# A two-layer token kernel: five groups of tiles, an early identity, an earlier inversion, register values loaded pair by pair

**Profile.** How to read it: one execution, slowest core, us unless ns; L and a number is a source line. 1 busy time by engine, 2 the same in 40 slices (tenths; PEclk the granted TensorE clock), 3 DMA queues, 4 the chain that set the end, 5 groups by cost and what they waited for, 6 DMA issues and landing times.

```text
span 127.9 us, 2474 instructions
## 1 busy us (share of the span) xinstructions
PE 104.5 (82%) x615; PEld 82.1 (64%) x615; DVE 77.4 (61%) x255; ACT 47.5 (37%) x117; POOL 65.8 (51%) x90
## 2 busy tenths in 40 slices
PE   0199879999999999999983999999999999990000
PEld 0194547987999764546642898988788788880000
DVE  1652547666856879866703476677888842489500
ACT  4049654665444247643721366662222300000000
POOL 7837785017954200003787877167748483066750
PEclk9999999999999999999998699999999999999855
DMA  2804998725699990000387565746745222794230
GB/s 65 272 0 118 326 303 294 288 72 193 186 299 354 384 369 28 0 5 3 119 233 202 168 199 157 238 171 228 261 169 205 82 85 82 259 338 187 83 122 0
DMA packets 13901, 22.87 MB, mean 179 GB/s; under 512 B 2096, under 2 KB 8640, under 8 KB 13888
## 3 DMA queue, kind: packets, MB, share of 16 engines
q1 hardware_dynamic: 10528, 12.22, 27.7%
q0 software_dynamic: 3360, 10.49, 25.9%
HBM read 11.56 MB, written 4.19 MB: 123 GB/s over the span
## 4 chain that ended last, share of the span: by engine, by line
PE 63%; DVE 11%; issue 10%; POOL 9%; POOLq 1%; ACT 1%; DVEq 0%
PE H L579 12%; PE Y L587 12%; PE M L538 10%; PE Y L492 8%; PE H L481 6%; PE H L508 6%; PE T L444 5%; POOL X L351 3%; POOL out L394 2%; DVE X L1118 2%; POOLq L40 1%; PE M L502 1%; POOL lane L302 1%; PE T L431 1%; POOL rstd L344 1%
## 5 line engine op out<-in xcount | busy, mean ns | idle before, releaser
L372 POOL DMA_INDIRECT XS<-table,source x16 | 16.2, 1012 | 20.6 <-issue 20.6
L389 POOL DMA_INDIRECT routed<-Y,dest x16 | 15.8, 988 | 10.6 <-POOLq L385 5.1
L579 PE MATMUL H<-XST,W 128*128 (+1 forms) x124 | 20.2, 287 | 0.3 <-issue 0.3
L587 PE MATMUL Y<-WD,AT 128*128 (+1 forms) x62 | 20.1, 407 | 0.2 <-DVE AT L1021 0.2
L579 PEld LDWEIGHTS H<-XST,W 128*128 128x128 f32 x124 | 17.2, 199 | 3.0 <-issue 1.8
L1028 DVE SCALAR_TENSOR_TENSOR Y<-Y,mask 128x256 f32 (+1 forms) x31 | 15.0, 483 | 4.1 <-issue 1.5
L508 PE MATMUL H<-XT,su 128*128 128x512 f32 x32 | 14.6, 600 | 0.0
L538 PE MATMUL M<-sd,GS 128*128 128x256 f32 x64 | 14.2, 381 | 0.0
L717 ACT ACTIVATE R<-H 128x128 f32<-128x128 f32 x31 | 8.6, 277 | 13.5 <-PE H L579 11.2
L538 PEld LDWEIGHTS M<-sd,GS 128*128 128x128 f32 x64 | 12.1, 190 | 2.3 <-issue 0.7
L1021 DVE TENSOR_TENSOR AT<-R 128x128 f32<-128x128 f32 x31 | 9.1, 294 | 6.5 <-ACT R L717 6.3
(11 more groups left out here) (163 smaller groups left out, 155.2 us busy)
## 6 DMA issues: line engine op xcount, KB each, us to landing
W<-WU SPq DMA_DIRECT2D x31, 128.0 KB
W<-WT SPq DMA_DIRECT2D x11, 256.0 KB, 4.1
WU<-in_L_ffn_w_up POOLq DMA_DIRECT2D x1, 2048.0 KB, 11.4
WD<-in_L_ffn_w_down POOLq DMA_DIRECT2D x1, 2048.0 KB, 14.9
XS<-routed SPq DMA_DIRECT2D x8, 256.0 KB, 5.1
ctx_raw<-in_ctx SPq DMA_DIRECT2D x2, 512.0 KB, 4.0
table<-XN SPq DMA_DIRECT2D x8, 128.0 KB, 7.3
su<-in_L_ffn_shared_up SPq DMA_DIRECT2D x1, 512.0 KB, 4.1
```

Of the source, the lines that this page charges most:

```text
L372: pool.indirect_dma_start(XS[:, r, :], None, table, bass.IndirectOffsetOnAxis(ap=source[:, r:r + 1], axis=0), bounds_check=TOKENS - 1, oob ...
L389: pool.indirect_dma_start(routed, bass.IndirectOffsetOnAxis(ap=dest[:, r:r + 1], axis=0), Y[:, r * D:(r + 1) * D], None, bounds_check=ROWS ...
L579: last = pe.matmul(H[use % 2][:, 0:P], W2[:, n % NW2, kb * F2:(kb + 1) * F2], XST[:, bass.ds(n * D - e * D + kb * P, P)], start=(kb == 0), ...
L587: pe.matmul(YB[use % 2][:, 0:D], AT[:, n % 2, :], WD[:, bass.ds(e * D, D)], start=True, stop=True).then_inc(y_ready, 1)
```

**Old kernel.**

| what | value |
|---|---|
| median of 3 runs | 131.13 us (130.03 to 131.27) |
| the profiled execution's own time | 129.67 us |
| its span in the trace | 127.9 us |
| busy: PE, VectorE (DVE), ScalarE (ACT), GpSimd (POOL) | 104.5, 77.4, 47.5, 65.8 us |
| mean granted clock of TensorE | 0.957 |
| PE busy from 18 to 30 us, fillers left in | 11.19 of 12.00 us |
| PE busy from 30 to 42 us | 12.00 of 12.00 us |
| PE busy from 66 to 70 us, granted clock | 1.40 of 4.00 us, 0.89 |
| PE busy from 70 to 86 us, granted clock | 16.00 of 16.00 us, 0.92 |
| chain that ended last, shares | PE 63%, DVE 11%, issue 10%, POOL 9% |

**Reference program.**

```python
def first(h, token_ids, W):              # 4 experts, one by token id; W = ctx (4, 256, 256) as Wg, Wu and Wd
    e_of = minimum(token_ids // 3125, 3)
    for e in range(4):
        g, u = silu(h @ W[e].T), h @ W[e].T
        out = where(e_of == e, (g * u) @ W[e].T, out)
    return out

def second(h):                           # 16 experts of 128, top 2; one shared of 512
    scores = sigmoid(h @ router_weight.T)
    idx = top 2 of (scores + e_bias) inside the best 2 of 4 groups
    w = scores[idx] / sum(scores[idx])
    routed = sum over idx of w * (relu(h @ w_up[e]) ** 2 @ w_down[e])
    return routed + relu(h @ shared_up) ** 2 @ shared_down

x = x + first(layernorm(x), token_ids, ctx)
x = x + second(layernorm(x))
```

**Change tried.** The groups of the first layer are tile 0, tile 1, tile 2, tiles 3 and 4, and tiles 5 to 7, with the roots at other places among the gathers, and PE, ScalarE and VectorE take tiles in another order. GpSimd makes the identity right behind the lanes, and the transposes wait for it alone. The first weight transfer goes out behind the first saved block. In the second layer the inversion stands behind one shared block of the upper half instead of two. PE loads 4 pair values before the loop and then one in each pass, where it loaded 27 in its first pass; VectorE loads 10 and then one in each pass, where it loaded 31 before the loop; the steps for GpSimd are computed inside the loop. There are 13, 4 and 4 filler matmuls in place of 17, 5 and 6.

```diff
--- before.py
+++ after.py
@@ -25,14 +25,15 @@
 CW = CT * P
 EPS = 1e-5
 TINY = 2.0 ** -120
-LN1_GROUPS = [(0, 1), (1, 3), (3, 6), (6, NT)]
-ROOT_BEFORE = {3: 0, 6: 1}
+LN1_GROUPS = [(0, 1), (1, 2), (2, 3), (3, 5), (5, NT)]
+ROOT_BEFORE = {3: 0, 4: 1, 5: 2, 7: 3}
 NW1, NW2 = 6, 6
 SD_EARLY = 1
 ADD_BEHIND = {0: 5, 1: 6, 3: 7}
 ROW_GROUPS = {0: 6, 7: 11}
 ZERO_PARTS = 4
-WARM_UP, KEEP_WARM, BRIDGE = 17, 5, 6
+WARM_UP, KEEP_WARM, BRIDGE = 13, 4, 4
+PE_AHEAD, DVE_AHEAD = 4, 10
 
 
 def build(nc, x, token_ids, ctx_w, router_w, e_bias, w_up, w_down, shared_up, shared_down, out):
@@ -254,10 +255,13 @@
             sp.dma_start(rw_raw[:], router_w).then_inc(rw_in, 16)
             sp.dma_start(bias[:], e_bias.rearrange("(o e) -> o e", o=1).broadcast_to([P, E2])).then_inc(bias_in, 16)
 
+            sp.wait_ge(w_saved, 1)
+            sp.dma_start(W1[:, 0, :], WT[:, 0:KB * F1]).then_inc(w1_in[0], 16)
             sp.wait_ge(pairs1_ready, 1)
-            e = pair_experts(mybir.EngineType.SP, e_reg1, 0, NW1, NT - 1, E1 - 1)
-            sp.wait_ge(w_saved, E1)
-            for n in range(NP1):
+            e = [0] + pair_experts(mybir.EngineType.SP, e_reg1, 1, NW1, NT - 1, E1 - 1)
+            for n in range(1, NP1):
+                if n < E1:
+                    sp.wait_ge(w_saved, n + 1)
                 if n == NW1:
                     e += pair_experts(mybir.EngineType.SP, e_reg1, NW1, NP1, NT - 1, E1 - 1)
                     sp.dma_start(su[:], shared_up.rearrange("(k p) n -> p k n", p=P)).then_inc(su_in, 16)
@@ -320,21 +324,23 @@
             count(expert_no[:], [[1, E2]])
             count(tile_no[:], [[P, NR], [0, K2 * NT]])
             count(token_no[:], [[1, NT]], channel=NT)
+            const(pool.memset(ident[:], 0.0))
             count(lane[:], [[1, P], [0, NT]])
             assert n[0] == CONSTS_PLACE
-            const(pool.memset(ident[:], 0.0))
-            const(pool.memset(same_token[:], 1.0))
-            const(pool.memset(tie_bound[:], -TINY))
             pool.wait_ge(consts, n[0])
             const(pool.affine_select(out=ident[:], in_=ident[:], compare_op=ALU.not_equal, fill=1.0, base=0,
                                      pattern=[[-1, P]], channel_multiplier=1))
-            const(pool.memset(same_token[:, :, 0], 0.0))
-            const(pool.affine_select(out=tie_bound[:], in_=tie_bound[:], compare_op=ALU.is_gt, fill=0.0,
-                                     base=0, pattern=[[1, GROUPS], [-1, GROUPS]], channel_multiplier=0))
+            assert n[0] == CONSTS_IDENT
             const(pool.memset(minus_half[:], -0.5))
             count(tile_end[:], [[P, E2]], base=P)
             count(pair_no[:], [[1, NP2]])
             count(pair_slot[:], [[P, NP2]], channel=1)
+            const(pool.memset(same_token[:], 1.0))
+            const(pool.memset(tie_bound[:], -TINY))
+            pool.wait_ge(consts, n[0])
+            const(pool.memset(same_token[:, :, 0], 0.0))
+            const(pool.affine_select(out=tie_bound[:], in_=tie_bound[:], compare_op=ALU.is_gt, fill=0.0,
+                                     base=0, pattern=[[1, GROUPS], [-1, GROUPS]], channel_multiplier=0))
             count(slot_no[:], [[0, K2], [P, NT]], channel=1)
             assert n[0] == CONSTS
 
@@ -352,8 +358,7 @@
                     X[:, t * D:(t + 1) * D], None, x_rows,
                     bass.IndirectOffsetOnAxis(ap=token_of[:, t:t + 1], axis=0),
                     bounds_check=TOKENS - 1, oob_is_err=False).then_inc(x_in[t], 16)
-            root(2)
-            root(3)
+            root(4)
             pool.wait_ge(xt_moved, NT)
             for t in range(NT - 1):
                 pool.wait_ge(mean_ready, t + 1)
@@ -413,7 +418,7 @@
                 last.then_inc(inverted1, 1)
 
             def transpose_w(e):
-                pe.wait_ge(consts, CONSTS)
+                pe.wait_ge(consts, CONSTS_IDENT)
                 pe.wait_ge(ctx_in[e // 2], 16)
                 for kb in range(KB):
                     for ib in range(KB):
@@ -598,24 +603,24 @@
             e = pair_experts(mybir.EngineType.PE, e_reg1, 0, NP1, NT - 1, E1 - 1)
             transpose_x1(0)
             hidden(0, e[0])
+            transpose_x1(1)
             warm_up(KEEP_WARM)
-            transpose_x1(1)
+            hidden(1, e[1])
+            project(0)
             transpose_x1(2)
-            project(0)
-            hidden(1, e[1])
+            project(1)
             hidden(2, e[2])
-            project(1)
             transpose_x1(3)
-            project(2)
             transpose_x1(4)
             hidden(3, e[3])
+            project(2)
+            hidden(4, e[4])
             transpose_x1(5)
-            hidden(4, e[4])
             project(3)
             hidden(5, e[5])
             transpose_x1(6)
+            project(4)
             transpose_x1(7)
-            project(4)
             for n in range(6, NP1):
                 hidden(n, e[n])
                 project(n - 1)
@@ -633,13 +638,12 @@
                 shared_up_block(m)
             rank_rows()
             shared_up_block(4)
-            shared_up_block(5)
             invert_rows()
-            shared_up_block(6)
-            shared_up_block(7)
+            for m in range(5, 2 * SB):
+                shared_up_block(m)
             pe.wait_ge(wd_in, 16)
             pe.wait_ge(pairs2_ready, 1)
-            e = pair_experts(mybir.EngineType.PE, e_reg2, 0, 4, NR - 1, E2 - 1)
+            e = pair_experts(mybir.EngineType.PE, e_reg2, 0, PE_AHEAD, NR - 1, E2 - 1)
             shared_down_tile(0)
             pe.wait_ge(dest_ready, 1)
             bridge(BRIDGE)
@@ -648,8 +652,8 @@
             for n in range(NP2 + 1):
                 if n < NP2:
                     slot_up(n, e[n])
-                if n == 0:
-                    e += pair_experts(mybir.EngineType.PE, e_reg2, 4, NP2, NR - 1, E2 - 1)
+                if PE_AHEAD + n < NP2:
+                    e += pair_experts(mybir.EngineType.PE, e_reg2, PE_AHEAD + n, PE_AHEAD + n + 1, NR - 1, E2 - 1)
                 if n:
                     slot_down(n - 1, e[n - 1])
                 if n + 2 < NR:
@@ -726,21 +730,19 @@
                 zero_rows(part)
             save_xt1(0)
             gate(0)
-            apply_norm(1, 2)
             save_xt1(1)
+            gate(1)
             save_xt1(2)
-            gate(1)
+            apply_norm(1, 4)
+            save_xt1(3)
             gate(2)
-            apply_norm(2, 4)
-            save_xt1(3)
-            apply_norm(2, 5)
             save_xt1(4)
             gate(3)
+            apply_norm(2, 7)
+            gate(4)
             save_xt1(5)
-            gate(4)
-            apply_norm(3, 7)
+            save_xt1(6)
             gate(5)
-            save_xt1(6)
             save_xt1(7)
             for n in range(6, NP1):
                 gate(n)
@@ -834,11 +836,17 @@
                 link(V.tensor_tensor(mask[:], e_at[:], e_of[:], ALU.is_equal))
                 dve.sem_inc(ready, 1)
 
-            def steps_of_tiles():
-                link(V.tensor_reduce(later[:], passed2[:].rearrange("p e t -> p t e"), AXX, ALU.add))
-                link(V.scalar_tensor_tensor(out=row_steps[:], in0=later[:], scalar=-1.0, in1=pair_no[:, 0:NR - 1],
-                                            op0=ALU.mult, op1=ALU.add))
-                V.tensor_scalar(steps_reg[:], row_steps[:], float(Y_SLOTS + E2), None, ALU.add).then_inc(steps_ready, 1)
+            def steps_step(i):
+                if i == 0:
+                    then(V.tensor_reduce(later[:], passed2[:].rearrange("p e t -> p t e"), AXX, ALU.add))
+                if i == 1:
+                    settle()
+                    then(V.scalar_tensor_tensor(out=row_steps[:], in0=later[:], scalar=-1.0,
+                                                in1=pair_no[:, 0:NR - 1], op0=ALU.mult, op1=ALU.add))
+                if i == 2:
+                    settle()
+                    V.tensor_scalar(steps_reg[:], row_steps[:], float(Y_SLOTS + E2), None, ALU.add
+                                    ).then_inc(steps_ready, 1)
 
             def norm_stats(t):
                 then(V.bn_stats(stats[:, t, :], X[:, t * D:(t + 1) * D]))
@@ -1036,43 +1044,47 @@
             dve.wait_ge(pairs1_ready, 1)
             pair_masks(E1, NP1, START1, gone1, e_of1, slot1, e_at1, mask1, pairs1_ready)
             e = pair_experts(mybir.EngineType.DVE, e_reg1, 0, NP1, NT - 1, E1 - 1)
-            dve.wait_ge(x_in[0], 16)
-            norm_stats(0)
-            norm_means(*LN1_GROUPS[0])
-            norm_var(0)
-            norm_root(0)
-            apply_norm(0)
-            for t in range(*LN1_GROUPS[1]):
+            def group_stats(group):
+                t0, t1 = LN1_GROUPS[group]
+                for t in range(t0, t1):
+                    dve.wait_ge(x_in[t], 16)
+                    norm_stats(t)
+
+            def group_var(group):
+                norm_means(*LN1_GROUPS[group])
+                norm_var(group)
+
```

(59 more changed lines are left out.)

**Forecast.** The prediction took the order of work on the nearly always busy PE to set the end. Its terms, 0.6 + 1.4 + 2.3 + 1.4 - 1.0 - 0.2 = 4.5 us, led from 131.1 to 126.6 us, range 124.5 to 129.2 us.

**After the run.** New time over old: 1.0133, so slower.

The changed kernel takes 131.92 us (median of 20 runs), the kernel before 130.27 us (median of 20). The ratio is 1.0133, with a 95% interval of 1.0101 to 1.0165: it is slower by 1.3%, where 3.4% faster was forecast.

The account below looks back on a forecast made before the run.

Parts of the forecast that it names:

- the 27 loads on PE and the 21 on VectorE: Second layer's pair loop: moved into the passes, the loads are mostly hidden by queued matmuls; 1.0 us added.
- strongest rival: Pair loop: each load stalls its engine without overlap, 0.2 us for each of 27, 5.4 us; 132.5 us; slower by over 1% 0.04.
- the early identity: Start of the first layer: identity made first, so the transfer of ctx becomes the limit; 0.6 us gained.
- PE's stop at the bundle of 27: Start of the pairs: loading four and ten values first removes PE's stop; 2.3 us gained.
- the slow stretch behind it: Pairs behind PE's stop: most of the stretch at a lower granted clock goes; 1.4 us gained.
- the groups: First layer: hidden(1) of tile 1 fills fillers and a wait before the next transposes; 1.4 us net gained.
- The inversion: Before the pairs: gathers gain 1 us, PE waits 0.6 us against 0.4 us of fewer bridges; 0.2 us lost.

Follow-up runs that it names:

- the last two experiments: Kernel before with only PE's loads moved into the passes, 132.43 us, ratio 1.0152; kernel before with only the five groups, 131.93 us, ratio 1.0093.

**Why the prediction was wrong.**

The forecast was 126.6 us, 3.4% faster; the kernel takes 131.92 us and is slower by 1.3% (1.0133, 1.0101 to 1.0165).

**The main cause: the loads of the pair values inside PE's passes.** With this part alone made in the kernel before, the time rose by 1.5% (ratio 1.0152, 1.0108 to 1.0195); with it alone taken back in the changed kernel, the ratio to the kernel before fell from 1.0133 to 0.9994 (0.9918 to 1.0071). The forecast gave the 27 loads on PE and the 21 on VectorE 1.0 us together, because "queued matmuls hide most". They hide little. A pass, one round of the loop over the pairs, takes 1.29 us with a load in place of 1.10 us while slots are still transposed, and about 1.15 us in place of about 0.95 us after that. Counted by the relus of ScalarE, the 27 intervals behind the fourth relu take 32.7 us with the change and 27.9 us before: 4.8 us, not 1.0. By their place in the program, 24 of the 27 loads stand in these intervals, 0.20 us for each; the other three stand in the intervals before. PE was busy for 12.00 of 12 us in that stretch before, and the passes became longer by what each load held it. The forecast had written down this course as its strongest rival, at 0.2 us for each load, and gave slower by over 1% a chance of 4%; its price for a load was right. (Its 132.5 us doesn't quite add up from its own terms: with no gain in the first layer at all they give 133.0 us, and 132.4 us with the early identity.) The profile's full PE spoke for the rival, and the step from "the loads queue among the matmuls" to "they are hidden" is the one that failed. Why the queued matmuls don't hide a load isn't shown, since the traces don't list the loads.

**VectorE's loads are not it.** With VectorE's 31 values loaded before its first product again, the changed kernel took 131.87 us and its pairs 38.25 us against 38.26 us.

**The stop and the slow clock were sized about right.** The forecast took 2.3 us for PE's stop at the bundle of 27 and 1.4 us for the slow stretch behind it, 3.7 us. From the first relu of the pairs to the fourth it took 7.12 us before and 3.61 us with the change, 3.5 us less with three single loads already in it, and the granted clock from 68 to 73 us rose from 0.66 to 1.00. With PE's loads alone put back to one bundle, both came back (2.24 us of stop, a clock of 0.70) and the passes fell to 1.10 us. 3.5 us won and 4.8 us lost make the 1.3 us that the pairs take longer.

**The first layer: the sign was wrong.** Forecast: 0.6 us by the early identity and 1.4 us net by the groups. The identity brought 0.64 us in the profiled execution (tokens found at 6.78 instead of 7.42 us), and 1.0 to 1.1 us in four others that have it (6.31 to 6.39 us), where the first half of `ctx` landed 3.6 us behind its issue and not 4.0 us. The groups cost: from the tokens found to the last sum of the layer it takes 36.62 us instead of 35.39 us. The five traces with the five groups have 36.4 to 37.3 us for this stretch, the three with the old groups 35.4 to 35.6 us. Tile 1 did run early, at 16.71 us. But tile 5 moved into the last group, with tiles 6 and 7; the group's root needs the gather of tile 7, which lands last, behind one more root on GpSimd, and PE stood 1.40 us in front of tile 5 at 26.43 us, where it used to have that tile from the group of tiles 3 to 5, at 25.12 us and without a wait. With the five groups alone the kernel before became 0.9% slower (1.0093, 1.0036 to 1.0150). The forecast looked at the front of the layer, where time was won, and not at the last group, where it was given back. The reverse edit, the old first layer in the changed kernel, moved the time by too little to be told (1.0122 against 1.0133), though the layer itself was 1.0 us shorter in its trace.

**The inversion** was forecast to lose 0.2 us and lost 0.28 us (13.91 and 14.19 us from the choice to the first pair): PE waits 0.59 us for the lanes, against 0.43 us less of filler matmuls, and the earlier gathers (the first slot's starts at 59.03 us instead of 59.70 us) win nothing, since PE works without a gap from 60 to 64 us either way.

In sum over the span of the two profiled executions: 0.64 us won, then 1.23, 0.28, 1.33 and 0.15 us lost, 2.35 us. Against the forecast of 4.5 us won that is a miss of 6.85 us: 3.8 us of it are the loads, 2.6 us the first layer, and less than 0.5 us all the rest. The 0.15 us behind the pairs weren't followed up, and neither the smaller numbers of filler matmuls nor the early first weight transfer were tried alone.

**What to carry to other kernels.**

Before a batch of register loads is spread over a loop, ask whether the engine has idle time in the loop's passes. Here TensorE had none, and the spread loads lengthened the passes by 0.19 us each, while one bundle of 27 stopped it for 2.45 us, 91 ns for each value. A stop in one place is easy to see in a profile, and removing it can still cost more than it did. When tiles are regrouped to start sooner, follow the last group as well: a group is ready when its last gather has landed, and each tile that moves into it waits for that.

**What the runs showed of the hardware.**

A load of registers from SBUF held PE for 0.19 us with one value inside a full pass and for 0.72 us with three, but the bundle of 27 stopped PE for only 2.45 us (undoing it, slow clock included, won about 3.5 us, net of three single loads). Three at once were no cheaper by the value than one; why 27 are was not tried, and how long the bundle's load itself ran isn't shown: a part of it could have run beside the matmuls in front. The Trainium skill, page "Runtime: NRT & Kernel Launch", section "Instruction fetch mechanics", puts a register load at about 200 ns for each register even in bulk; by the same page's section "Terms" these are loads from HBM, where the values here lie in SBUF. The hold of PE by the loads of one and of three comes near that figure (0.19 and 0.24 us a value); the stop for the bundle of 27, at 91 ns each, doesn't, and the measurement decides.

The slow clock is not tied to the stop alone. In the profiled execution of the changed kernel with three values loaded in every third pass, PE's waits in front of the pairs were those of the changed kernel, 0.59 us at the inversion, yet the clock fell behind them to its lower level:

```profile
56.00:60.00 4.00, 3.69 (x28) 2.54 (x29) 2.79 (x9) 0.98 (x2) 1.14 (x1) 0.87 0.00 0
60.00:64.00 4.00, 4.00 (x8) 1.69 (x7) 2.31 (x6) 1.96 (x4) 3.08 (x4) 0.70 0.50 140
```

With the change those stretches had 1.00. Why it fell in one and not in the other is left open. Nor did the kernel before always pay for it: of 17 executions taken beside the last two experiments, three had a mean granted clock of 0.97 and took 128.2 to 128.6 us, and the other fourteen had 0.936 to 0.959 and took 129.6 to 131.4 us. So the clock's share of the time changes from one execution to the next by 1 us and more; where the slow stretches stood in these executions isn't shown, since only one execution of each kernel has a trace.
